# A vision layer with expert routing: a rebuilt expert stage with a spare product ahead of each tile's transpose

**Profile.** One profiled execution on the slowest core, in us unless ns is written; L12 is line 12 of the kernel. 1 busy time (PEld: TensorE's weight loads), 2 busy tenths in 40 slices (PEclk: granted clock), 3 DMA queues, 4 the chain that ended last, 5 costly groups with the idle time before them and its releaser, 6 DMA issues.

```text
span 378.6 us, 6699 instructions
## 1 busy us (share of the span) xinstructions
PE 294.6 (78%) x1987; PEld 194.3 (51%) x1987; DVE 272.0 (72%) x740; ACT 172.9 (46%) x356; POOL 131.0 (35%) x139
## 2 busy tenths in 40 slices
PE   3799526399999999999999999578876959999000
PEld 3569216376555545546546464227655847787000
DVE  2792685789899999998998989664831523229895
ACT  1462124165567466565565665233433527653100
POOL 3420000055265026336162361520374555557100
PEclk9998556599999999999999999886555555555555
DMA  7690000049600000000000000001110012300036
GB/s 190 159 169 2 0 1 2 4 196 416 275 2 1 2 0 9 6 3 13 2 6 8 1 14 2 9 18 31 39 38 13 11 27 44 81 14 12 26 91 164
DMA packets 14396, 19.89 MB, mean 53 GB/s; under 512 B 9996, under 2 KB 11609, under 8 KB 13466
## 3 DMA queue, kind: packets, MB, share of 16 engines
q1 hardware_dynamic: 11318, 14.88, 13.6%
q10 hardware_dynamic: 900, 2.95, 3.1%
q0 software_dynamic: 2144, 1.64, 1.6%
HBM read 7.02 MB, written 12.79 MB: 52 GB/s over the span
## 4 chain that ended last, share of the span: by engine, by line
DVE 38%; PE 26%; issue 9%; ACT 4%; another core or an unknown queue 1%; SPq 1%; ACTq 1%; DMA 0%; DVEq 0%; POOL 0%
DVE esum L1530 13%; PE pR L1001 5%; PE pR L1094 3%; PE pS L1094 2%; PE pS L982 2%; PE pS L984 2%; DVE big L1645 2%; PE pR L1038 1%; ACT ex L736 1%; PE pR L1019 1%; PE pR L1022 1%; PE pS L1081 1%; PE pS L1080 1%; ACT hm L799 1%
## 5 line engine op out<-in xcount | busy, mean ns | idle before, releaser
L1530 DVE TENSOR_TENSOR esum<-esum,ex 128x896 f32<-128x896 f32 x77 | 85.8, 1114 | 7.9 <-issue 3.7
L1001 PE MATMUL pR<-ex,V 128*64 128x448 f32 x336 | 84.2, 560 | 0.0
L736 ACT ACTIVATE ex<-pS 128x896 f32<-128x896 f32 (+1 forms) x61 | 53.6, 885 | 39.9 <-PE pS L984 38.8
L616 POOL DMA_INDIRECT results<-ex,xtile x39 | 40.1, 1028 | 54.3 <-DVE ex L1566 45.5
L982 PE MATMUL pS<-QH,KHL 128*64 128x448 f16 x229 | 45.6, 358 | 0.6 <-DVE QL L1338 0.6
L984 PE MATMUL pS<-QL,KHL 128*64 128x448 f16 x229 | 45.6, 357 | 0.0
L563 POOL TENSOR_TENSOR ps_small<-ps_small,half_neg 112x4 f32<-112x4 f32 x12 | 19.9, 1657 | 62.8 <-DVE ps_small L1407 39.5
L608 POOL DMA_INDIRECT records<-record,slot x28 | 33.8, 1206 | 19.1 <-issue 9.6
L736 ACT ACTIVATE ex<-pR 128x896 f32<-128x896 f32 (+1 forms) x30 | 26.7, 891 | 15.5 <-PE pR L984 14.5
L799 ACT ACTIVATE hm<-pS,eb1s 128x128 f32<-128x128 f32 x78 | 24.2, 362 | 17.1 <-PE pS L1081 6.8
L1001 PEld LDWEIGHTS pR<-ex,V 128*64 128x64 f32 x336 | 25.9, 139 | 9.2 <-issue 2.3
(11 more groups left out here) (275 smaller groups left out, 565.3 us busy)
## 6 DMA issues: line engine op xcount, KB each, us to landing
records<-xtile SPq DMA_DIRECT2D x7, 1155.0 KB, 12.8
ew<-in_L_ffn_w SPq DMA_DIRECT2D x3, 512.0 KB, 8.8
xtile<-records SPq DMA_DIRECT2D x39, 33.0 KB, 1.8
img<-in_x SPq DMA_DIRECT2D x6, 196.0 KB
img<-in_x ACTq DMA_DIRECT2D x6, 196.0 KB
out_h<-big SPq DMA_DIRECT2D x6, 140.0 KB
out_h<-big ACTq DMA_DIRECT2D x6, 140.0 KB
results<-ex,xtile POOLq DMA_INDIRECT x39
```

The costliest lines, as they stand in the source:

```text
L616: nc.gpsimd.indirect_dma_start(results[r], bass.IndirectOffsetOnAxis(xtile[:, t, D:D + 1].bitcast(U32), 0), ytile[:, t], None, bounds_chec ...
L736: nc.scalar.activation(o, i, ACT.Exp, scale=1.0 / (SPLIT * SPLIT)).then_inc(s_exp, 1)
L1001: i = MM(pR[t * D:(t + 1) * D, 0, 0:BLK], tile_values(2 * p + t), ex[:, g % NE, t], start=(p == 0), stop=(p == LAST - t))
L1530: i = V_.tensor_tensor(total, total, ex[:, g % NE], ALU.add)
```

**Timings so far.**

| | before |
|---|---|
| median of 3 runs | 383.55 us |
| profiled execution, its own time | 380.36 us |
| its span | 378.6 us |
| granted clock of TensorE, mean of the span | 0.782 |
| PE busy | 294.6 us (78%) |
| DVE busy | 272.0 us (72%) |
| ACT busy | 172.9 us (46%) |
| POOL busy | 131.0 us (35%) |
| first transpose of a tile starts | 256.4 us |
| last eviction of a tile starts | 348.6 us |
| last scatter starts | 352.8 us |

**Computes.**

```python
h = tok(x)                                  # patches, layernorms, three products
f = l2norm(h)                               # 64 wide
att = softmax(f @ f.T) @ f                  # over all tokens
h = layernorm(h + l2norm(0.8 * f + 0.2 * att))
# feed-forward, D = 64, F = 256, E = 8
idx, prb = top1(softmax(h @ gate_w + gate_b))
kept = position_in_expert(idx) < C
hmid = relu(buf[e] @ w1[e] + b1[e])         # buf[e]: the tokens of expert e
ybuf = hmid @ w2[e] + b2[e]
h = layernorm(h + ybuf[idx, pos] * prb * kept)
```

**Modification.** Seven things change at once, all around the experts' stage.

- In front of each tile's transpose TensorE computes one product of 128x128 f16 weights with 448 columns whose result nobody reads. Six such products stand ahead of the first tile, and four after the second.
- The bias b1 is no longer an operand of ScalarE's ReLU. It is split into three bf16 pieces and added by a product with 3 rows, twice per tile (128 columns each), so that one ReLU takes 256 columns and ScalarE no longer reads the expert's number.
- ScalarE evicts the output product in place of VectorE.
- The tiles of a round are loaded in groups of 1, 1, 1, 2, 2, 3, 4, 4, 4, 4 in place of groups of 5, and the numbers in the table are read a group at a time.
- The copies of the dropped tokens' results (`keep_dropped`) go from ScalarE to VectorE.
- The steps of the last block's routing, and GpSimd's scatter of the last block's rows, stand at other places among the tiles.
- The pieces of both biases go through DRAM.

```diff
-LOADS = 5
+LOADS = [1, 1, 1, 2, 2, 3, 4, 4, 4, 4]
...
+            sp.dma_start(pieces, bias_of[:]).then_inc(st_pieces, 16)
+            sp.wait_ge(st_pieces, 16)
+            sp.dma_start(b1p[:], pieces[:, :, 0:F].rearrange("e k f -> k e f")).then_inc(ld_b2p, 16)
+            sp.dma_start(b2p[:], pieces[:, :, F:F + D].rearrange("e k d -> k e d")).then_inc(ld_b2p, 16)
...
-            for t in range(4, 14):
+            for t in range(4, 10):
                 scatter_results(t)
             scatter_rows(last)
-            for t in range(14, NTILE):
+            for t in range(10, NTILE):
                 scatter_results(t)
...
-                for k in range(FC):
-                    nc.scalar.activation(hm[:, t % 3, k], pS[:, t % 2, k * 128:(k + 1) * 128], ACT.Relu,
-                                         bias=eb1s[:].rearrange("p (e k) -> p e k", k=FC)[:, bass.ds(e, 1), k]
-                                         ).then_inc(s_relu, 1)
+                nc.scalar.activation(hm[:, t % 3].rearrange("p k n -> p (k n)"), pS[:, t % 2, 0:FC * 128],
+                                     ACT.Relu).then_inc(s_relu, 1)
+
+            def take_tile(t):
+
+                act.wait_ge(s_Y, t + 1)
+                nc.scalar.activation(ytile[:, t], pY[t % 3], ACT.Copy, scale=xtile[:, t, D + 1:D + 2]).then_inc(s_yv, 1)
...
             for t in range(NTILE):
-                relus(t, e)
+                relus(t)
+                if t:
+                    take_tile(t - 1)
                 if t + 2 < NTILE:
                     take_columns(t + 2)
...
+            def idle(n):
+
+                for _ in range(n):
+                    MM(pS[:, 2, 0:BLK], KHL[:, 0:128], QH[:, 0:BLK], start=True, stop=True)
...
+                MM((pS[:, 3] if t % 2 == 0 else pR[:, 0])[:, 64:64 + BLK], KHL[:, 0:128], QH[:, 0:BLK],
+                   start=True, stop=True)
                 pe.transpose(pX[t % 2], x16[:, t, 0:128], ident16[:]).then_inc(s_T, 1)
...
                 for k in range(FC):
                     o, q = pS[:, t % 2, k * 128:(k + 1) * 128], slice(k * 128, (k + 1) * 128)
-                    MM(o, ew1h[:, bass.ds(e, 1), q].rearrange("p a f -> p (a f)"), xh[:, t % 3], start=True, stop=False)
+                    MM(o, b1p[:, bass.ds(e, 1), q].rearrange("p a f -> p (a f)"), ones_w[:], start=True, stop=False)
+                    MM(o, ew1h[:, bass.ds(e, 1), q].rearrange("p a f -> p (a f)"), xh[:, t % 3], start=False, stop=False)
...
             pe.wait_ge(s_exp, PAIRS)
-            experts = {}
-            for t in range(2):
-                experts[t] = tile_expert(t)
-                if t == 1:
-                    pe.wait_ge(s_att, NB)
-                turn_tile(t)
+            idle(6)
+            experts = tile_experts(TILE_GROUPS[0])
+            turn_tile(0)
+            pe.wait_ge(s_att, NB)
+            experts.update(tile_experts(TILE_GROUPS[1]))
+            turn_tile(1)
+            idle(4)
...
             post_blend(last)
             post_length(last)
             last_length_root()
-            take_tile(0)
+            post_weight(last - 1)
             post_center(last)
             post_variance(last)
...
             keep_copies()
-            for t in range(24, 33):
-                take_tile(t)
-            final_finite(0)
-            take_tile(33)
-            final_bounds(0)
-            take_tile(34)
-            final_beyond(0)
...
+            keep_dropped(1)
+            for r in range(NR):
+                final_finite(r)
+                final_bounds(r)
+                final_beyond(r)
+                final_add(r)
+                final_select(r)
+                final_center(r)
+                final_norm(r)
+                for c in range(COPIES):
+                    choose(r, c)
```

More of the change, by code:

```diff
@@ L89, in load_groups @@
     for r in range(NR):
-        for t in range(RTILE0[r], RTILE0[r] + RTILES[r], LOADS):
-            groups.append(range(t, min(t + LOADS, RTILE0[r] + RTILES[r])))
+        t, end = RTILE0[r], RTILE0[r] + RTILES[r]
+        for n in LOADS:
+            if t < end:
+                groups.append(range(t, min(t + n, end)))
+                t += n
     return groups
@@ L118, in layout @@
                         ("gp", 1), ("bp", 1), ("wp2", D2), ("bp2", D), ("stack", D), ("base", ROWS), ("image", ROWS),
-                        ("ramp", E), ("gate_b", E), ("gate_w", E), ("eb1", E * FC), ("ids", W), ("offset", NR * E), ("reset", E * GW),
+                        ("ramp", E), ("gate_b", E), ("gate_w", E), ("ids", W), ("offset", NR * E), ("reset", E * GW),
                         ("tiles", max(RTILES)), ("strict", ROWS)):
@@ L177, in pack @@
     put("gate_w", v["L0_ffn_gate_w"])
-    put("eb1", v["L0_ffn_b1"].reshape(E * FC, 128).T)
     r = np.arange(ROWS)[:, None]
@@ L190, in add, with vit_layer @@
     return n + k if k else n
-def vit_layer(nc, packed, x, w1, w2, b2, out, records, results):
+def vit_layer(nc, packed, x, w1, w2, b1, b2, out, records, results, pieces):
     with ExitStack() as ctx:
@@ L233, in vit_layer @@
         ew2 = sb("ew2", [128, E * FC, D])
-        eb1s = sb("eb1s", [128, E * FC])
         wmax = sb("wmax", [128, 8])
@@ L275, in vit_layer @@
         ident16 = sb("ident16", [128, 128], F16)
-        ones_b2 = sb("ones_b2", [PIECES, 128], BF16)
+        ones_w = sb("ones_w", [PIECES, 128], BF16)
         ones_sq = sb("ones_sq", [ROWS, ROWS])
@@ L284, in vit_layer @@
         hm = sb("hm", [128, 3, FC, 128])
-        b2r = sb("b2r", [1, PIECES, E * D])
-        b2_of = sb("b2_of", [1, PIECES, E * D], BF16)
+        bias_r = sb("bias_r", [E, PIECES, F + D])
+        bias_of = sb("bias_of", [E, PIECES, F + D], BF16)
+        b1p = sb("b1p", [PIECES, E, F], BF16)
         b2p = sb("b2p", [PIECES, E, D], BF16)
@@ L413, in vit_layer @@
         s_fill = sem("s_fill")
-        s_b2, ld_b2, ld_b2p = sem("s_b2"), sem("ld_b2"), sem("ld_b2p")
+        s_b2, ld_b2, ld_b2p, st_pieces = sem("s_b2"), sem("ld_b2"), sem("ld_b2p"), sem("st_pieces")
         sc_row = [sem(f"sc_row{r}") for r in range(NR)]
@@ L425, in vit_layer @@
         s_od = sem("s_od")
-        s_oc = sem("s_oc")
         s_out = sem("s_out")
@@ L472, in _ @@
             sp.dma_start(ew2[:], w2.rearrange("e (c p) d -> p (e c) d", p=128)).then_inc(ld_w2, 16)
-            sp.dma_start(b2r[:, 0], b2).then_inc(ld_b2, 16)
+            sp.dma_start(bias_r[:, 0, 0:F], b1).then_inc(ld_b2, 16)
+            sp.dma_start(bias_r[:, 0, F:F + D], b2).then_inc(ld_b2, 16)
             sp.wait_ge(s_f, 1)
@@ L483, in _ @@
             sp.wait_ge(s_b2, 5)
-            for k in range(PIECES):
-                sp.dma_start(b2p[k:k + 1].rearrange("p e d -> p (e d)"), b2_of[:, k]).then_inc(ld_b2p, 16)
+            sp.dma_start(pieces, bias_of[:]).then_inc(st_pieces, 16)
+            sp.wait_ge(st_pieces, 16)
+            sp.dma_start(b1p[:], pieces[:, :, 0:F].rearrange("e k f -> k e f")).then_inc(ld_b2p, 16)
+            sp.dma_start(b2p[:], pieces[:, :, F:F + D].rearrange("e k d -> k e d")).then_inc(ld_b2p, 16)
             for g, tiles in enumerate(TILE_GROUPS):
@@ L493, in _ @@
                         sp.wait_ge(s_fill, 16 * sum(FILLS))
-                for t in tiles:
-                    start = sp.value_load(tab_s[0:1, t:t + 1], min_val=0, max_val=SROWS[r] - 128)
+                _, starts = nc.values_load_multi_w_load_instructions(
+                    tab_s[0:1, tiles[0]:tiles[-1] + 1], engines=(mybir.EngineType.SP,), min_val=0, max_val=SROWS[r] - 128)
+                for t, start in zip(tiles, starts):
                     sp.dma_start(xtile[:, t], records[r][bass.ds(start, 128)]).then_inc(ld_x[g], 16)
@@ L565, in split_bias @@
             def split_bias():
-                pool.wait_ge(ld_b2, 16)
+                pool.wait_ge(ld_b2, 32)
                 for k in range(PIECES):
@@ L570, in split_bias @@
                         pool.wait_ge(s_b2, 2 * k - 1)
-                        nc.gpsimd.tensor_tensor(b2r[:, k], b2r[:, k - 1], b2_of[:, k - 1], ALU.subtract).then_inc(s_b2, 1)
+                        nc.gpsimd.tensor_tensor(bias_r[:, k], bias_r[:, k - 1], bias_of[:, k - 1], ALU.subtract).then_inc(s_b2, 1)
                         pool.wait_ge(s_b2, 2 * k)
-                    nc.gpsimd.tensor_copy(b2_of[:, k], b2r[:, k]).then_inc(s_b2, 1)
+                    nc.gpsimd.tensor_copy(bias_of[:, k], bias_r[:, k]).then_inc(s_b2, 1)
             def length_root(j):
@@ L744, in exponentials @@
                         dropped_rows(j - 2)
-                    if j and p == 9:
+                    if j and p == 10:
                         h2_rows(j - 1)
@@ L791, in take_columns, with relus @@
                 nc.scalar.copy(xh[:, t % 3], pX[t % 2]).then_inc(s_xt, 1)
-            def relus(t, e):
+            def relus(t):
                 act.wait_ge(s_H, t + 1)
@@ L806, in _ @@
             take_values(last)
-            act.wait_ge(s_wscale, 1)
             take_columns(0)
-            e = tile_expert(0)
             take_columns(1)
```

(104 more changed lines are left out.)

14 lines of the change are left out of this document (1 added, 13 removed).

**After the run.** The kernel now needs 6.6% more time.

The change made the kernel slower: 409.79 us (median of 10 runs, 404.72 to 411.95) against 383.38 us before. The ratio is 1.0662, with a 95% interval of 1.0629 to 1.0695. It is the ratio of the means of the fast runs, and two of the ten after the change, 411.4 and 411.95 us, count as slow.

The account below looks back on a forecast made before the run. Bounds: TensorE's low clock, GpSimd's scatters, VectorE's late last steps. With the clock held, scatters end at 320 us; last steps (round 1's 11.7) and store (3.7) give span 342, plus 5 to the median, plus 7 allowance: 354 us, range 343 to 387.

Parts of the forecast that it names:

- the denser stream holds the clock: Experts' tiles on TensorE: the added products would keep the granted clock at 2.4 GHz, as in attention; taken as likelier.
- what a tile costs at the full clock: Experts' tiles on TensorE: at 2.4 GHz a tile was to take (1.77 + 0.6) / 2 = 1.2 us.
- The size of the bias products: TensorE, each tile: 256 bias columns priced by columns at 0.11 us per 128, within 0.6 us of added work.
- The forecast's own way to the other side: Clock stays at 0.5: tiles take 39 x 2.37 = 92 us, time about 388 us; chance of slower 0.27.
- GpSimd sets the pace at 1.27 us a scatter: Experts' tiles: GpSimd's scatters at 0.97 + 0.30 us each would bound the stage, ending at 320 us.
- round 0's last steps, freed from the evictions, would hide behind the tiles: VectorE: results in by about 306 us, round 0's last steps then take about 20 us, not held among evictions.

**Why the prediction was wrong.**

**The main cause.** The change adds two kinds of product to each tile, a spare one of 448 columns and two with 3 rows that add the bias b1. Together they take 1.0 us of TensorE's time at a granted clock of 0.5, and for most of the stage TensorE is what the tiles wait for: 2.77 us a tile against 1.77. With both kinds of added product left out again the kernel took 382.6 us, the same as before the change (383.8 in the same runs), against 409.8 with them. So the added products are all of the loss. Each kind was also left out alone (the second number is the distance of two tiles that nothing holds back, at the low clock):

| time, tiles apart | with the spare product | without it |
|---|---|---|
| with b1's products | 409.8 us, 2.77 us | 398.4 us, 2.39 us |
| without b1's products | 386.7 us, 2.11 us | 382.6 us, 1.74 us |

**The step that failed: that the denser stream holds the clock.** I took it as the likelier case that the clock would stay at 2.4 GHz, as in attention, and forecast 354 us from it. The rows of before did not carry that: they showed TensorE's records busy nearly throughout the tiles at a clock of 0.5, so busy records alone were no sign of a high clock, and nothing in them said how much more was needed. What the runs showed in its place: with both additions the clock fell to 0.5 at 270 us, 11 us into the tiles, with TensorE's records busy for 3.86 of the 4 us before, and 32 of 39 tiles ran at 1.2 GHz. The additions move the fall by little. With three spare products per tile, which took 430.5 us, the clock held until TensorE stood still at 278 to 282 us, and the whole execution had 231 us of full clock in place of 220. With one spare product it was 224 us in place of 217 without the bias products, and not clear of the spread with them. The clock came back among the tiles in one kernel only, that of before with the spare product added, once and for 3.4 us. Three spare products per tile, in a stretch of 58 us with TensorE's records busy for all of it, stayed at 0.50. What the clock goes by, no run here shows. The Trainium skill (TensorE: Matmul & The Clock Gate, What's actually happening) says that the array is given its full clock after a sustained stretch of being busy. The trace does not agree if busy is read off the records: 58.00 us of 58.00 did not bring the full clock.

**The second step that failed: what a tile costs at the full clock.** I halved the low-clock tile, (1.77 + 0.6) / 2 = 1.2 us, and so let GpSimd set the pace at 1.27 us. The tiles of after that did run at the full clock stand 1.71 us apart with TensorE's records unbroken. The spare product halves from 0.38 to 0.19 us, but from a product with 128 rows to one with 3, or back, it takes 0.15 to 0.16 us there against 0.22 to 0.24 at the low clock. So even a clock that held would hardly have given 354 us. An estimate from these numbers: 32 tiles at 1.71 in place of 2.77 us are 34 us less than 409.8, some 376 us, with everything else as it is. That would have been faster than before, by some 7 us and not by the 30 of the forecast.

**The size of the bias products was wrong, also on the slower side.** I counted 256 columns, 0.21 us a tile. They take 0.62 to 0.66 (1.32 us against 0.70 from transpose to b2's product; 2.77 against 2.11 us a tile without them), and leaving them out gave 23.1 us. Each stands between f16 products with 128 rows, has only 3 and is bf16, and its weights are not loaded ahead. The trace of the changed kernel, timeline of the weight loads:

```profile
347.54 0.10 PEld L1082 LDWEIGHTS pS<-ones_w,b1p 3*128 x1 [0.20 <-issue]
347.75 0.10 PEld L1083 LDWEIGHTS pS<-xh,ew1h 128*128 x1
347.77 0.11 PEld L1084 LDWEIGHTS pS<-xh,ew1l 128*128 x1
```

The weights of w1's second piece (L1084) are loaded 0.02 us after those of the first, while the first's product runs and 0.06 us ahead of their own at 347.83. Those of the bias product and those of the first piece behind it (L1083) begin together with their products. So the time shows up where rows and type change; no run changed one of the two without the other. The Trainium skill (TensorE: Matmul & The Clock Gate, Step-by-step: what each phase is for) says that a weight load is pulled ahead of running matmuls only where the row groups don't conflict or the background buffer is its target. The trace agrees in that one load is pulled ahead between two products with 128 rows and none at the changes of rows; which of the two conditions fails there, no run here shows. The forecast's own way to the other side, a clock that stays at 0.5, was put at 388 us with tiles 2.37 us apart. With 2.77 it would have been 39 x 0.40 = 16 us more, 404 us, near the 409.8. So the clock decided the sign, and this term put even the slow case below the result. The range ended at 387 us, short of the slow case's own 388, though that case had a chance of 0.27.

**That GpSimd sets the pace at 1.27 us a scatter** was no bound of the changed kernel: it waited 51.6 us for evictions. The pace itself was right, since from 319.8 to 324.9 us five scatters that were ready follow each other 1.28 us apart, but TensorE's 1.71 us at the full clock lie above it.

**That round 0's last steps, freed from the evictions, would hide behind the tiles** was half right. VectorE was free for them, but one of them, a square, is ScalarE's, and it stands behind the last tile's eviction in ScalarE's program: VectorE waited 19.8 us for it. With the square moved behind tile 32 alone the kernel took 404.9 us, 4.9 less. Without that, the end after the last eviction shrank only from 29.7 to 26.5 us. I had followed VectorE's program only, and not the engine that its steps wait for.

**Why the additions cost 27.2 us and not 39 x 1.0.** The first seven tiles run at the full clock, where a tile takes 1.71 us with the additions and 1.43 to 1.52 with neither, so they lose 0.3 us each or less, and not 1.0. Where waits hold back tiles of the faster kernel, the loss is less than 1.0, too: 0.91 on average from tile 23 to 38 (2.77 against 1.86). The spare product costs 11.4 us beside the bias products, and 4.1 without them; by the distance of the tiles it would be 38 x 0.37 = 14. Part of the difference is the 7 us of full clock that it adds where the bias products are absent. And every kernel has waits in the middle of the tiles that hold back tiles at either speed, in which slower tiles lose less. In the changed kernel ScalarE stands still for 4.1 us at 277 us and 8.9 us at 318. In the one with neither addition transposes lie 7.1 us apart at 276 us, and 5.3 and 10.4 at 305 and 310 us. In the longer wait of the changed kernel VectorE stands still too, for 10.7 us until 328.2, although the product that it reads was done by 320.8, while GpSimd goes on; so by the profile it isn't a TensorE product that VectorE waits for. The profile names no releaser for these waits, and no run here took one away; what they wait for stays open, and so does how the 12 us split between these causes.

**What to carry to other kernels.**

Before feeding an engine extra work to raise its clock, price that work at the low clock: if the engine is the one that all wait for, the price is certain and the clock isn't. Price the good case, too, from rows at the full clock and not by halving, since here a tile fell from 2.77 to 1.71 us only. Don't read a small shift of the clock off one execution of each kernel, since the same instructions lost it at 264 us in one and at 270 us in another. Price a small product by the distance to the next one in a stretch with the same changes of shape, since here 3-row products between 128-row ones cost three times their columns. And when steps are moved to hide them behind other work, follow each step that they wait for on the other engines, too: one instruction left behind the last tile held 4.9 us.

**What the runs showed of the hardware that was not expected.**

- TensorE's records were busy for 58.00 of 58.00 us with three 448-column spare products in each 3.51 us, at a granted clock of 0.50; in the changed kernel, the clock fell at 270 us with 3.86 of the last 4 us busy, while in the kernel with the spare product alone it was 1.00 from 266 to 270 us with 2.70 of 4 busy. Spare products in front of the transposes prolonged the full clock (by some 7 us with one and no bias products, by 11 with three in place of one). Among the tiles the clock came back once, for 3.4 us, in the kernel before with the spare product added.
- Two products with 3 rows of weights (bf16), set between products with 128 (f16), took 0.62 us at 1.2 GHz for 2 x 128 columns, and two of 128 rows with as many columns 0.21. The step across such a change shrinks only from 0.22-0.24 to 0.15-0.16 us at 2.4 GHz.
- At the low clock the distance of two tiles is the same to 0.01 us over 16 tiles (2.76 or 2.77 us), while in the middle of the tiles ScalarE stands still twice, for 4.1 and 8.9 us, with no releaser in the profile, and VectorE with it the second time. The other kernels have such waits at other times and of other lengths.
